# Scatters of two transfers ahead of moved rows, the query product ahead of low parts, and nine products of zeroes

## The edit

The scatter of a tile is two transfers in place of four, by a layout in DRAM in which a diagonal's two halves lie one behind the other, each row of 512 values; the load takes both halves. The bottom features now always lie in partitions 64 to 127. SyncE loads the first two pieces of weights after the input has arrived, then clears, and issues two scatters and three loads ahead of the moved rows. Three splits of weights during the attention go to later windows. TensorE runs two products of zeroes (fp32r) at the start in place of two fp32 products of the identity, five before the first rows are turned and two after it, and the first query product goes ahead of the first low part. ScalarE's order changes in the opening, and VectorE tests the samples' bounds after the slopes.

```diff
-    HIGH_AT = [1, 2, 3]
-    LOW_AT = [2, 3, 4]
+    HIGH_AT = [7, 8, 9]
+    LOW_AT = [8, 9, 10]
...
-    WARM_UPS = 2
+    WARM_UPS, WARM_ROWS, WARM_SHORT = 2, 5, 2
...
             for b in range(2):
-                for f in range(2):
-                    row = (2 * (t % 2) + b) * P + (b ^ f) * HB
-                    to = bass.AP(tensor=diag_dram.tensor, offset=row * 2 * NH * HB,
-                                 ap=[[2 * NH * HB + NH, HB], [NH * HB, 2], [1, NH]])
-                    eng.dma_start(to, parts[b * HB:(b + 1) * HB, t, :, f, :].bitcast(F32)
-                                  ).then_inc(parts_out[t % 2], 16)
+                to = bass.AP(tensor=diag_dram.tensor, offset=(2 * (t % 2) + b) * 2 * P * NH * HB,
+                             ap=[[NH * HB + NH, HB], [HB * NH * HB, 4], [1, NH]])
+                eng.dma_start(to, parts[b * HB:(b + 1) * HB, t].rearrange("p a f h -> p (a f) h").bitcast(F32)
+                              ).then_inc(parts_out[t % 2], 16)
...
                 sp.wait_ge(s["zeroed"], 1)
+                for loaded in (*x_loaded, s["proj_loaded"]):
+                    sp.wait_ge(loaded, 16)
+                for n in range(2):
+                    load_weights(n)
                 for r in range(2):
                     sp.dma_start(diag_dram[r], diagonal[:, 0].bitcast(F32)).then_inc(s["cleared"], 16)
-                for n in range(FIRST_RAWS):
+                for n in range(2, FIRST_RAWS):
                     load_weights(n)
...
-                    sp.dma_start(diagonal[:, j % ND].bitcast(F32), diag_dram[2 * (t % 2) + j % 2]
+                    src = bass.AP(tensor=diag_dram.tensor, offset=(2 * (t % 2) + j % 2) * 2 * P * NH * HB,
+                                  ap=[[NH * HB, P], [P * NH * HB, 2], [1, NH * HB]])
+                    sp.dma_start(diagonal[:, j % ND].rearrange("p (a n) -> p a n", a=2).bitcast(F32), src
                                  ).then_inc(diag_loaded[j % ND], 16)
 
-                move_rows()
                 sp.wait_ge(s["cleared"], 32)
+                sp.wait_ge(s["cleared_odd"], 32)
                 sp.wait_ge(s["parts_ready"], 1)
                 spread(sp, 0)
-                load_diagonal(0)
-                load_diagonal(1)
-                sp.wait_ge(s["cleared_odd"], 32)
                 spread(sp, 1)
-                for j in range(2, NJ):
+                for j in range(3):
+                    load_diagonal(j)
+                move_rows()
+                for j in range(3, NJ):
...
-                    if j == 2:
+                    if j == 3:
                         for n in range(NRAW, NSTAGED):
                             load_weights(n)
...
                 weights_low_first(1)
                 turned_rows(1)
+                weights_low_first(2)
                 weights_high(3)
-                weights_low_first(2)
                 queries(1)
-                for n in range(4, EARLY):
-                    weights_high(n)
-                    weights_low_first(n - 1)
-                weights_low_first(EARLY - 1)
+                weights_low_first(3)
+                weights_high(4)
+                weights_low_first(4)
+                weights_high(5)
                 for j in range(2):
                     bottom_features(j)
+                weights_low_first(5)
+                weights_high(6)
+                weights_low_first(6)
...
-                        nc.tensor.matmul(ps[:], ident[:], ident[:].unsqueeze(1).broadcast_to([P, 4, P]), start=True, stop=True)
+                        nc.tensor.matmul(ps[:], diagonal[:, ND - 1, 0:P], diagonal[:, ND - 1, 0:NH * HB], start=True, stop=True)
...
+                    pe.wait_ge(s["zeroed"], 1)
+                    warm_up(WARM_UPS, turn[3])
                     pe.wait_ge(s["ident_ready"], 1)
-                    warm_up(WARM_UPS, turn[3])
...
                 project()
+                warm_up(WARM_ROWS, low_ps[1])
                 turn_rows(0)
+                warm_up(WARM_SHORT, low_ps[1])
+                queries(0)
                 weights_low_first(0)
-                queries(0)
                 weights_low_first(1)
...
                 samples(slice(0, 2))
                 slopes(0)
+                inside(slice(0, 2))
                 extremes(slice(0, 2))
```

More of the change, by code:

```diff
@@ L424, in load_diagonal @@
                     t = j // 2
-                    sp.wait_ge(parts_out[t % 2], 64 * (t // 2 + 1))
+                    sp.wait_ge(parts_out[t % 2], 32 * (t // 2 + 1))
                     if j >= ND:
                         sp.wait_ge(s["exponents"], SLOTS_BEFORE[j - ND + 1])
-                    sp.dma_start(diagonal[:, j % ND].bitcast(F32), diag_dram[2 * (t % 2) + j % 2]
+                    src = bass.AP(tensor=diag_dram.tensor, offset=(2 * (t % 2) + j % 2) * 2 * P * NH * HB,
+                                  ap=[[NH * HB, P], [P * NH * HB, 2], [1, NH * HB]])
+                    sp.dma_start(diagonal[:, j % ND].rearrange("p (a n) -> p a n", a=2).bitcast(F32), src
                                  ).then_inc(diag_loaded[j % ND], 16)
-                move_rows()
                 sp.wait_ge(s["cleared"], 32)
+                sp.wait_ge(s["cleared_odd"], 32)
                 sp.wait_ge(s["parts_ready"], 1)
                 spread(sp, 0)
-                load_diagonal(0)
-                load_diagonal(1)
-                sp.wait_ge(s["cleared_odd"], 32)
                 spread(sp, 1)
-                for j in range(2, NJ):
+                for j in range(3):
+                    load_diagonal(j)
+                move_rows()
+                for j in range(3, NJ):
                     if j % 2 and (j + 1) // 2 < NT:
@@ L631, in bottom_features @@
                 def bottom_features(j):
-                    w, own, other = (slice(0, window(j)[3] * P), slice(j % 2 * HB, (j % 2 + 1) * HB),
-                                     slice((1 - j % 2) * HB, (2 - j % 2) * HB))
+                    w, own = slice(0, window(j)[3] * P), slice(j % 2 * HB, (j % 2 + 1) * HB)
                     act.wait_ge(s["away_ready"], j // 2 + 1)
@@ L637, in bottom_features @@
                         act.wait_ge(s["exponents"], SLOTS_BEFORE[j - NF + 1])
-                    nc.scalar.activation(features[other, j % NF, w], away[own, j // 2 % 2, w], ACT.Identity,
+                    nc.scalar.activation(features[HB:P, j % NF, w], away[own, j // 2 % 2, w], ACT.Identity,
                                          bias=less_kmin[own, j // 2:j // 2 + 1]).then_inc(s["bottom_ready"], 1)
@@ L1128, in samples, with inside @@
                     step_of(V.tensor_tensor(at, at, over(centers[:, tiles], of), ALU.add))
-                    step_of(V.tensor_tensor(at, at, over(phase[:, tiles], of), ALU.add))
+                    seq(V.tensor_tensor(at, at, over(phase[:, tiles], of), ALU.add))
+                def inside(tiles):
+                    at, ok = pos[:, tiles], valid[:, tiles]
+                    seq.wait()
                     step_of(V.tensor_scalar(ok, at, 0.0, None, ALU.is_ge))
@@ L1221, in top_features @@
                         dve.wait_ge(s["exponents"], SLOTS_BEFORE[j - NF + 1])
-                    V.tensor_scalar(features[own, j % NF, w], away[own, j // 2 % 2, w], kmax[own, j // 2:j // 2 + 1], 0.0,
+                    V.tensor_scalar(features[0:HB, j % NF, w], away[own, j // 2 % 2, w], kmax[own, j // 2:j // 2 + 1], 0.0,
                                     ALU.subtract, ALU.min).then_inc(s["top_ready"], 1)
```

## The program it belongs to

```python
freq = sigmoid(wp[:, :, 0, :]) * 15.0 + 1.0          # wp = silu(xn @ w_wave + b_wave)
phase = tanh(wp[:, :, 1, :]) * 16.0
decay = sigmoid(wp[:, :, 2, :]) * 9.5 + 0.5          # then the mean of each over the heads
q = silu(xn @ w_query + b_query).reshape(b, l, H, POS)
sample_pos = centers + stride_grid * freq_avg + phase_avg
idx = clip(int(sample_pos), 0, l - 1)
values = xn[idx]
rel = abs(stride_grid) * freq_avg
scores = (q @ key_weight)[..., None] * rel * SCALE   # masked where sample_pos is outside
attn = softmax(scores) * exp(-rel / decay_avg) * mask
attn = attn / (attn.sum(-1) + 1e-8)
out = einsum('blhsd,blhs->blhd', values, attn)
out = silu((out * se_gate(out)) @ w_out)             # x = x + out, then the experts on layernorm(x)
```

## The kernel as it stood

| | before |
|---|---|
| median of 3 runs (lowest to highest), us | 222.58 (221.89 to 223.76) |
| profiled execution: its own time, us | 224.65 |
| profiled execution: span of the profiled core (of all 8), us | 223.0 (217.5 to 223.0) |
| PE busy, us (share) | 203.5 (91%) |
| DVE busy, us (share) | 160.5 (72%) |
| ACT busy, us (share) | 157.5 (71%) |
| chain that ended last: PE, SyncE's queue, DMA, DVE | 74%, 6%, 5%, 5% |

### Its profile

One profiled execution on the slowest core, in us unless ns is written; L12 is line 12 of the kernel. 1 busy time (PEld: TensorE's weight loads), 2 busy tenths in 40 slices (PEclk: granted clock), 3 DMA queues, 4 the chain that ended last, 5 costly groups with the idle time before them and its releaser, 6 DMA issues.

```text
span 223.0 us, 4879 instructions; the slowest of 8 cores (217.5 to 223.0 us)
## 1 busy us (share of the span) xinstructions
PE 203.5 (91%) x1317; PEld 148.4 (67%) x1317; DVE 160.5 (72%) x405; ACT 157.5 (71%) x291; POOL 57.1 (26%) x53
## 2 busy tenths in 40 slices
PE   6997955769999899979899999999999999999993
PEld 2964423547777546657568668888887888888882
DVE  6635787848878874796559679999888556666662
ACT  2357384976999476978397777779578777777760
POOL 4306020210202100200023455477222303333332
PEclk9999796988999999999999999999999999999999
DMA  4999515665445323220347011011110311111301
GB/s 141 256 262 215 157 31 182 193 190 148 142 111 186 95 99 95 97 91 9 64 157 255 0 49 49 16 36 47 47 50 3 96 47 51 47 47 47 96 3 47
DMA packets 15053, 22.03 MB, mean 99 GB/s; under 512 B 6146, under 2 KB 7715, under 8 KB 15027
## 3 DMA queue, kind: packets, MB, share of 16 engines
q1 hardware_dynamic: 14497, 21.45, 33.6%
q10 hardware_dynamic: 530, 0.26, 0.4%
HBM read 18.01 MB, written 2.79 MB: 93 GB/s over the span
## 4 chain that ended last, share of the span: by engine, by line
PE 74%; SPq 6%; DMA 5%; DVE 5%; issue 5%; ACT 3%; DVEq 0%; POOL 0%; ACTq 0%; POOLq 0%
PE bank L844 10%; PE bank L931 8%; PE bank L947 8%; PE bank L953 8%; PE bank L952 8%; PE bank L932 7%; PE bank L933 7%; PE bank L864 6%; DMA diagonals<-parts 3%; SPq L380 3%; DMA operands<-diagonals 2%; PE bank L763 2%; PE bank L769 2%; PE bank L794 1%; PE bank L887 1%
## 5 line engine op out<-in xcount | busy, mean ns | idle before, releaser
L1363 DVE TENSOR_TENSOR operands<-weightT,operands 128x512 fp32r<-128x512 f32 x72 | 57.6, 810 | 24.7 <-ACT operands L708 23.2
L704 ACT ACTIVATE weightT<-bank 128x512 f32<-128x512 f32 x72 | 43.5, 604 | 19.1 <-PE bank L933 18.4
L844 PE MATMUL bank<-operands 128*128 128x512 f32 x144 | 41.5, 424 | 8.2 <-DMA operands<-diagonals 6.7
L708 ACT ACTIVATE operands<-bank 128x512 fp32r<-128x512 f32 x72 | 43.2, 600 | 0.0
L551 POOL TENSOR_TENSOR acc<-acc,work 128x512 f32<-128x512 f32 x15 | 27.2, 1814 | 54.8 <-DVE work L1386 54.6
L844 PEld LDWEIGHTS bank<-operands 128*128 128x128 f32 x144 | 26.4, 197 | 20.4 <-issue 16.0
L931 PE MATMUL bank<-xT_hi,w_hi 128*128 128x512 f32 x72 | 29.3, 407 | 0.5 <-ACT operands L708 0.5
L952 PE MATMUL bank<-operands,w_hi 128*128 128x512 f32 x72 | 28.7, 398 | 0.0
L947 PE MATMUL bank<-operands,w_hi 128*128 128x512 f32 x72 | 28.6, 397 | 0.0
L932 PE MATMUL bank<-xT_lo,w_hi 128*128 128x512 f32 x72 | 28.5, 397 | 0.0
L933 PE MATMUL bank<-xT_hi,w_lo 128*128 128x512 f32 x72 | 28.5, 396 | 0.0
(11 more groups left out here) (223 smaller groups left out, 300.4 us busy)
## 6 DMA issues: line engine op xcount, KB each, us to landing
operands<-diagonals SPq DMA_DIRECT2D x16, 512.0 KB, 3.9
work<-gates_by_expert SPq DMA_DIRECT2D x16, 256.0 KB, 3.2
stage<-in_w SPq DMA_DIRECT2D x10, 256.0 KB, 8.5
diagonals<-operands SPq DMA_DIRECT2D x4, 512.0 KB, 9.1
sums<-in_w SPq DMA_DIRECT2D x4, 256.0 KB, 5.0
moved<-in_w SPq DMA_DIRECT2D x3, 256.0 KB, 4.5
diagonals<-parts SPq DMA_DIRECT2D x32, 4.0 KB, 2.5
moved<-xn SPq DMA_DIRECT2D x1, 420.0 KB
```

The lines of the kernel that those rows point to most:

```text
L704: nc.scalar.activation(hid[:, n % NHID], ups[n % len(ups)][:], ACT.Silu)
L708: nc.scalar.activation(hid_hi[:, m % 2, k], ups[n % len(ups)][:], ACT.Silu).then_inc(s["hidden_hi"], 1)
L844: ins = nc.tensor.matmul(turn[n % NX][:], features[:, j % NF, cols], diagonal[:, j % ND, a * NH * HB:(a + 1) * NH * HB], start=a == 0, sto ...
L1363: V.tensor_tensor(hid_lo[:, m % 2, k], hid[:, n % NHID], hid_hi[:, m % 2, k].bitcast(F32), ALU.subtract).then_inc(s["hidden_lo"], 1)
```

## On the chip

Slower: a run takes 0.64% more time than it did.

The kernel is slower: 223.86 us against 222.58 us (medians of 7 runs each), a ratio of 1.0064 with a 95% interval of 1.0033 to 1.0094. Ratios are taken from undisturbed executions, medians from all, so the two can differ a little.

What follows compares the result with a forecast made beforehand. The prediction took TensorE's waits for diagonals, then VectorE's pace, to bound the opening and first windows: 3.15 us of VectorE idle time and about 0.9 us for earlier features, 222.6 less 4.0, gave 218.6 us, range 215.8 to 222.4 us.

Steps and rivals of the forecast that it cites:

- SyncE's order keeps the diagonals back, and scatters ahead of the moved rows free it: Opening, SyncE's queue: putting the scatter first removes about 1.9 us, two issues in place of four up to about 1.6 us.
- VectorE takes over the pace in the early windows: First attention windows: once diagonals come early VectorE sets the pace, so not all 6.73 us of TensorE's waits is won.
- The gain of 4.0 us: Opening and first windows: VectorE's 3.15 us idle while waiting for TensorE, plus about 0.9 us for features that start sooner.
- The five zeroes before the turned rows cost 2.1 us, set against the query product's earlier place: Opening, TensorE: five products at 0.415 us each are pure delay unless the clock gains; set against the earlier query product.
- the rival: Opening: zeroes and the later first warm-up delay VectorE's run by some 3 us, about 224.5 us; no chance of its own.
- Nothing for the three later conversions: Attention windows: the three weight conversions moved to later windows keep their work, so nothing was counted for them.
- The way to the other side: The rival: rows and wave parameters some 3 us later, nothing won back, about 224.5 us; no chance of its own.

## Looking back

### Why the prediction was wrong

The main cause of the slowdown is the nine products of zeroes, the part of the change that was to speed TensorE up. With the seven around the first turned rows taken out, the changed kernel went from 1.0064 to 0.9971 of the time before (intervals 1.0033 to 1.0094 and 0.9940 to 1.0002); with the two at the start replaced by the old identity products as well, to 0.9937 (0.9910 to 0.9965). The scatters and the transfer order alone, on the old kernel, gave 0.9921. The change thus held a gain of some 1.8 us and spent it, and 1.3 us more, on the zeroes: on a later run of VectorE in the opening and on a lower TensorE clock from about 120 us on. With the three weight conversions back in the early windows, taking the seven out brought only 1.0026 to 1.0001, which is within the noise; so the size of their harm holds for the kernel as changed. Forecast and result lie 5.3 us apart, by these ratios some 2.2 us in the gain and 3.1 us in the zeroes.

- **SyncE's order keeps the diagonals back, and scatters ahead of the moved rows free it: right.** In the changed kernel both scatters are issued by 25.8 us, and on the profiled core all three waits for diagonals are gone.
- **VectorE takes over the pace in the early windows: right.** On the profiled core its 3.15 us of idle time before the first gather vanished, its share of the chain went from 5% to 15%, and ScalarE waited 3.39 us for it with exponentials queued behind. On all eight cores TensorE then waited 1.27 to 2.96 us for an exponential, until 47.9 to 49.5 us.
- **The gain of 4.0 us: mis-sized.** It was read from the slowest core: 3.15 us of it is VectorE's idle time before the first gather, and that was 1.26 us at most on the other seven cores. That core was an outlier: its experts began at 110.1 us, those of the other seven at 104.6 to 106.8 us, and its late fourth diagonal had let TensorE go on only at 48.22 us, where the cores whose TensorE waited for it too had it by 45.9 us. The transfers alone made the median core's experts 1.1 us earlier, and the kernel 0.0079 faster, about 1.8 us.
- **The five zeroes before the turned rows cost 2.1 us, set against the query product's earlier place: the step that failed.** The price was near (2.48 us in the timeline), the offset was not. The transposes behind the zeroes feed ScalarE's copy of the turned rows. The query product needs that copy: in spite of its earlier place it began at 16.5 us in the median, not 15.0 us. The wave parameters stand behind the copy in ScalarE's order; so the reduction of the waves began at 17.3 us, not 14.8 us, and VectorE's first window at 26.2 us, not 24.3 us. In the old kernel no cost of five zeroes alone could be seen (1.0001, interval 0.9958 to 1.0044): the query product behind them ran in 1.02 us on all eight cores, as against 1.53 to 1.91 us on six of them without the zeroes, and TensorE waited for late diagonals in any case. The sum has to be made on the branch that paces, in the order that the change itself makes.
- **The start was named only in the rival, without a term of its own: missing.** Two short products of zeroes (1.19 us) in place of two long ones of the identity (3.5 to 3.75 us) left the projection of the waves at 3.45 us on all eight cores, where the old start has it at 2.0 to 2.9 us on four of eight. With the zeroes at the start came a stretch of granted clock 0.81 from 120 us on, which lengthened the experts from 109.5 us to 110.1 or 111.3 us on six of eight cores; with the identity back no core had it. The step in time from that exchange alone, 0.9971 to 0.9937, is within overlapping intervals.
- **Nothing for the three later conversions: too simple.** Two of the three stand in the first half's chain, where TensorE's waits rose from 0.43 to 0.95 us and from under 0.8 to 1.37 us. Put back, these waits return, but the early windows pay; with the zeroes present the ratio fell to 1.0026, without them it rose to 1.0001, all within overlapping intervals. Their net effect stays open.
- **The way to the other side, zeroes and a later warm-up delaying rows and wave parameters by some 3 us, VectorE's run by as much, and nothing won back, 224.5 us:** this came nearest, at 223.9 us, and was given too little weight. Its mechanism is the one that acted, but the match of the number is in part luck: the waves came 2.5 us later and VectorE's first window 1.9 us, the transfers did win some of it back, and the lower clock from 120 us on was not in it.

### What to carry to other kernels

A profile of the slowest core shows that core's accidents: compare its waits with the same rows on the other cores before taking them as a gain. An idle-looking engine is free to run fillers only where nothing behind them in order feeds the engine that sets the pace; follow the outputs through every in-order queue, here from TensorE's transposes over ScalarE's copy to wave parameters that never needed the transposes. And test a filler by itself: here taking seven products out, with nothing else changed, brought back 0.0093 of the time, more than the change had lost.

### What the runs showed of the hardware

What TensorE ran at its start set the speed of what followed. The same sixteen records of the wave projection took 2.04 us at the shortest and 3.45 us at the longest. In the trace's clock records the first record of full clock (1.00, 2.4 GHz) begins between 4.8 and 7.0 us on 23 of the 32 cores profiled with the identity products at the start, and on none of the 32 with the zeroes, where it begins between 14.4 and 20.6 us; on every core where it begins that late, in either kind, the projection took 3.45 us. (A profile's page shows 1.00 ahead of the first record too, where nothing is recorded.) Ahead of it lay 3.4 to 3.75 us of identity products, or 1.19 us of zeroes. The long start did not always help: on four of eight cores of the old kernel the projection took 3.45 us behind it too. Nor did the speed last: where it was granted early, the records show 0.50 (1.2 GHz) again from 8.8 to 11.8 us on. The two starts differ in length, in the values multiplied and in when they begin (1.9 and 3.5 us); which of these matters was not parted. The Trainium skill, "TensorE: Matmul & The Clock Gate", section "What's actually happening", says that the throttled state is the default and that activity releases it. The durations agree.

The granted clock has a third value here. In the trace's clock records it is 0.8125, beginning at 119.2 to 121.2 us, for 4.1 to 15.1 us, with the same length on the two cores of a pair: in the kernel after 15.1 us on cores 4 to 7, 4.5 us on cores 2 and 3, none on 0 and 1. It came on 22 of the 32 cores profiled with zeroes at the start and on none of the 32 with the identity there. The same page, section "Seeing it yourself", tells of a peak-current limiter that takes a whole die of cores under dense products to 13/16 of the clock while the load lasts. The level agrees; here it ended after 15.1 us at most while the products went on, and it did not always take the whole die. Exchanging the start alone took it from four of eight cores to none, in one profiled execution each, so the start decides whether it comes in these runs; why something at 2 to 4 us acts at 120 us was not found and stays open.
